# Six PSUM score banks of a two-pass attention, three and three against two and four

**Profiler page.** How to read it: one execution, slowest core, us unless ns; L and a number is a source line. 1 busy time by engine, 2 the same in 40 slices (tenths; PEclk the granted TensorE clock), 3 DMA queues, 4 the chain that set the end, 5 groups by cost and what they waited for, 6 DMA issues and landing times.

```text
span 2180.0 us, 37785 instructions; the slowest of 8 cores (2148.3 to 2180.0 us)
## 1 busy us (share of the span) xinstructions
PE 1753.8 (80%) x11440; PEld 750.6 (34%) x11490; DVE 1448.9 (66%) x2525; ACT 991.9 (46%) x1833; POOL 617.2 (28%) x366
## 2 busy tenths in 40 slices
PE   3997499999898999999999996636668877868755
PEld 1443144334333334334344432213223333333322
DVE  1347467777767767677767735884778787687762
ACT  0354267777767666676777771002322322322200
POOL 2000007999999988940000002220000000000000
PEclk9999599999999989999999998767879988989977
DMA  9888434665565658643433426442001103104131
GB/s 155 202 240 248 116 61 93 122 129 118 119 126 113 122 101 132 114 77 56 59 47 59 57 35 191 144 126 83 0 10 30 39 0 116 39 0 126 29 106 58
DMA packets 248058, 207.13 MB, mean 95 GB/s; under 512 B 193977, under 2 KB 214458, under 8 KB 247354
## 3 DMA queue, kind: packets, MB, share of 16 engines
q1 hardware_dynamic: 216762, 150.17, 29.9%
q0 software_dynamic: 31104, 54.54, 12.7%
HBM read 143.31 MB, written 52.96 MB: 90 GB/s over the span
## 4 chain that ended last, share of the span: by engine, by line
PE 53%; DVE 18%; issue 10%; DMA 8%; ACT 7%; SPq 2%; another core or an unknown queue 1%; DVEq 0%; ACTq 0%; POOL 0%; POOLq 0%
PE pss L453 9%; PE psc L530 7%; PE pss L1012 6%; DMA wst<-w_in 6%; PE pss L419 5%; PE pss L1029 5%; PE psm L536 5%; PE pss L461 5%; PE pss L473 3%; DVE acc L1153 3%; DVE h L1131 2%; PE psc L1029 2%; PE pss L435 1%; DVE mx L695 1%; ACT h L1079 1%
## 5 line engine op out<-in xcount | busy, mean ns | idle before, releaser
L610 ACT ACTIVATE pt<-pss 128x512 bf16<-128x512 f32 x1024 | 559.9, 596 | 264.9 <-PE pss L473 161.3
L695 DVE TENSOR_REDUCE mx<-pss 128x1 f32<-128x512 f32 (+4 forms) x688 | 380.9, 584 | 126.1 <-PE pss L419 71.4
L692 DVE TENSOR_REDUCE mx<-pss 128x1 f32<-128x512 f32 (+4 forms) x576 | 321.3, 583 | 156.5 <-PE pss L435 103.7
L1012 PE MATMUL pss<-xqt,w1q 128*128 128x512 bf16 x995 | 253.2, 412 | 107.5 <-DVE h L1131 105.4
L453 PE MATMUL pss<-qt,kt 64*128 64x512 bf16 x1024 | 286.6, 388 | 39.0 <-ACT pt L610 27.4
L419 PE MATMUL pss<-kt,qt 64*128 64x512 bf16 x1024 | 273.6, 391 | 24.2 <-DVE mx L695 16.0
L1079 ACT ACTIVATE h<-pss,cbi,cw 128x512 f32<-128x512 f32 x128 | 98.7, 777 | 419.6 <-PE pss L1012 353.8
L461 PE MATMUL pss<-mrow,sel 64*128 64x512 bf16 (+3 forms) x1392 | 258.9, 326 | 0.0
L1029 PE MATMUL pss<-w2s,xq 128*128 128x512 fp8e4 x768 | 218.5, 395 | 28.8 <-DVE y L1201 13.0
L799 POOL TENSOR_SCALAR wst<-wst 128x1024 f32<-128x1024 f32 x64 | 232.2, 3628 | 10.6 <-POOL wst L797 10.6
L536 PE MATMUL psm<-pt,onesb 128*64 128x512 bf16 x1024 | 202.7, 393 | 0.0
(11 more groups left out here) (168 smaller groups left out, 2323.4 us busy)
## 6 DMA issues: line engine op xcount, KB each, us to landing
wst<-w_in SPq DMA_DIRECT2D x64, 512.0 KB, 5.1
wst<-w_in POOLq DMA_DIRECT2D x64, 512.0 KB, 5.2
w2s<-w2q_d SPq DMA_DIRECT2D x32, 512.0 KB, 3.6
f_d<-fbuf SPq DMA_DIRECT2D x64, 192.0 KB, 2.1
cb<-f_d SPq DMA_DIRECT2D x64, 192.0 KB, 6.1
u_d<-pw SPq DMA_DIRECT2D x64, 192.0 KB, 6.0
xr<-x_in SPq DMA_DIRECT2D x16, 512.0 KB, 3.8
x_d<-xr SPq DMA_DIRECT2D x16, 512.0 KB, 2.6
```

What stands on the lines that cost most here:

```text
L610: e.activation(self.pt[:, o:o + 512], self.ebank(j), AF.Exp).then_inc(s["e_done"], 1)
L692: r = e.reduce_max(self.mx[:, o + c:o + c + 1], b[:, 0:k], axis=AX)
L695: r = e.reduce_max(self.mx[:, n:n + 1], b[:, k:512], axis=AX)
L1012: m = e.matmul(self.f1bank(f), self.w1q[:, kc * DH + hc * 128: kc * DH + hc * 128 + 128], self.xqt[:, kc * S + b * 512: kc * S + b * 512 + ...
```

**Timings so far.**

| what | value |
|---|---|
| time, median of 3 | 2243.78 us (2170.8 to 2255.85) |
| the profiled execution's own time | 2181.55 us |
| its span on the slowest core | 2180.0 us |
| TensorE matmul busy | 1753.8 us, 80% |
| VectorE busy | 1448.9 us, 66% |
| ScalarE busy | 991.9 us, 46% |
| GpSimd busy | 617.2 us, 28% |
| stretch 300 to 1200 us: TensorE, VectorE, ScalarE busy | 834.4, 639.0, 628.7 us |

**Computes.**

```python
Q = (x @ Wq.T).reshape(B, S, H, dk)
K = (x @ Wk.T).reshape(B, S, H, dk)
V = (x @ Wv.T).reshape(B, S, H, dk)
rel_idx = jnp.clip(pos[None, :] - pos[:, None], -32, 32) + 32
rel_k = rel_k_emb[rel_idx]
rel_v = rel_v_emb[rel_idx]
scores = jnp.einsum('bihd,bjhd->bhij', Q, K) * inv_sqrt_dk
scores = scores + jnp.einsum('bihd,ijd->bhij', Q, rel_k) * inv_sqrt_dk
attn = jax.nn.softmax(scores, axis=-1)
ctx = jnp.einsum('bhij,bjhd->bihd', attn, V)
ctx = ctx + jnp.einsum('bhij,ijd->bihd', attn, rel_v)
out = ctx.reshape(B, S, D) @ Wo.T + b_o
```

**Patch.** The first pass's banks become 0 and 1, ScalarE's become 2 to 5. Every wait on `mx` asks for one more maximum than before at the same bank number, every wait on `e_done` for one eviction less. The same instructions run in the same order.

```diff
     def rbank(self, j):
-        return self.bank(j % 3)
+        return self.bank(j % 2)
     def ebank(self, j):
-        return self.bank(3 + j % 3)
+        return self.bank(2 + j % 4)
...
     def pe_rel(self, e, pr, i):
-        if j >= 3:
-            e.wait_ge(s["e_done"], j - 2)
+        if j >= 4:
+            e.wait_ge(s["e_done"], j - 3)
...
     def pe_first(self, e, T):
-            if j >= 3:
-                e.wait_ge(s["mx"], j - 2)
+            if j >= 2:
+                e.wait_ge(s["mx"], j - 1)
...
     def pe_second(self, e, pr, u):
-            if j + hp >= 3:
-                e.wait_ge(s["e_done"], j + hp - 2)
+            if j + hp >= 4:
+                e.wait_ge(s["e_done"], j + hp - 3)
...
     # pe_window, pe_mrow and the one matmul of the weights' scale
-        e.wait_ge(s["e_done"], j - 2)
+        e.wait_ge(s["e_done"], j - 3)
```

**Forecast.** The prediction took TensorE's in-order stream to set the pace in attention, so added waits cost time. 62 + 34 + 15 - 30 = 81 us on 2181.6 us; it named 2258 us, range 2195 to 2335.

**Effect.** New time over old: 1.0181, so slower.

| what | before | after |
|---|---|---|
| median of 4 | 2209.74 us (2170.8 to 2255.85) | 2214.65 us (2212.28 to 2261.32) |
| ratio to before | 1 | 1.0181, 95% interval 1.0147 to 1.0215 |
| the profiled execution's own time | 2181.55 us | 2215.04 us |
| TensorE matmul busy | 1753.8 us | 1773.9 us |
| VectorE, ScalarE busy | 1448.9, 991.9 us | 1448.3, 987.8 us |

The medians hold executions in which one die ran at a lower clock; the ratio leaves these out and is the result: slower by 1.8%, about 39 us of the 2176 us that the kernel before takes without them. The forecast had 81 us.

What follows compares the result with a forecast made beforehand.

Steps and rivals of the forecast that it cites:

- steps with a band: First pass in attention: with two maxima banks, TensorE's second head waits 0.35 us longer in 176 band steps: 62 us lost.
- the other steps: First pass in attention: a wait for maxima of 0.1 us in each of the other 336 steps: 34 us lost.
- the row maximum: Around a pair's row maximum, where TensorE waits already: 0.5 us more in 31 places, perhaps 15 us lost.
- exps no longer waited for: TensorE's waits for exps at the scores' and window's matmuls: four exp banks save 30 of 37.3 us.
- the forecast's ceiling: Attention's listed waits, 26.9 and 10.4 us for exps and 13.2 for maxima, are nearly all a better split could remove.
- The rival, that VectorE has over a quarter of the stage idle and absorbs the lost bank: In attention TensorE's pauses merely move and only 30 us of exp waits go: 2150 us; chance of faster 0.05.

**Why the forecast had the direction and twice the size.**

The main cause of the measured 1.8% is the lost bank of VectorE's maxima. With two banks for the first pass and ScalarE still at three, the kernel took 84 us (3.86%) more than before; ScalarE's fourth bank gives 45 us of it back. That it is VectorE's reading that does not fit is shown by reading half of each bank: 131 us faster in the changed kernel, with two banks, and only 29 us faster in the kernel before, with three.

The forecast summed 62 us for steps with a band, 34 us for the other steps and 15 us around the row maximum, less 30 us for exps no longer waited for: 81 us, in a range of 2195 to 2335 us. (81 us on its 2181.6 is 2262.6; it named 2258.) Measured are 39 us and 2214.65. The mechanism, a loss at the maxima and a smaller gain at the exps, is right. The loss was taken too large and the gain too small, and both errors go the same way, so 2214.65 lies near the lower end of the range. The forecast's chance of 0.66 was for a loss of more than 2%; the measured 1.8% (1.5 to 2.2) lies at that line, mostly on the side that it gave 0.29.

The lengths of the steps, from the starts of the first pass's matmuls in the traces of core 4 (us), show where the time went. A step goes from one start of the first head to the next, so the step in which the second head waits for a bank is the one after the band. The core's difference is larger than the chip's 39 us: in the mean of all eight cores the stretch takes 1076.8 us before, 1166.9 with two maxima and three exp banks, and 1119.8 after the change, which is 90 us of loss and 47 of gain.

| stretch of attention | before | two maxima banks, three exp banks | the change, two and four |
|---|---|---|---|
| first 20 steps, first pass alone | 39.8 | 47.3 | 49.3 |
| 169 steps that follow a step with a band | 345.7 | 394.1 | 387.6 |
| 322 other steps | 648.5 | 688.0 | 654.3 |
| second pass alone, to the projection | 40.4 | 41.5 | 36.0 |
| sum | 1074.4 | 1170.8 | 1127.2 |

**The loss, 111 us against 84 by the run: each wait was taken too long.** The forecast let the second head wait 0.35 us longer behind each step with a band and 0.1 us longer behind each other step. It had read 0.45 us from one band step; in the band step shown of the changed kernel the second head leaves 0.66 us behind the first, so the wait is there. Its average is smaller: with the lost bank alone the gap from the first head's start to the second's grew by 43.6 us over the 169 steps behind a band (35.3 to 78.9), 0.26 us each, and by 21.3 us over the 322 others (46.3 to 67.6), 0.07 us each. That is two thirds to three quarters of what was forecast. In the table the steps behind a band grew by 48 us (forecast 62) and the others, which hold the row maximum, by 39 (forecast 49). This split hangs on where a step is taken to begin: counted between the starts of the second heads, the steps with a band grew by 62 us and the others by 26. Only their sum, 88 us, and the gaps do not hang on it, so no single term can be called the one that failed. The first 20 steps, 7.5 us, were left out of the forecast. With the bands issued right behind their scores the changed kernel took the same time (ratio 1.0189, 1.0122 to 1.0256, against 1.0181), so their place in the order is not shown to matter.

**The gain, 30 us against 45: mis-sized because it was read from the table of waits.** The forecast credited 30 of the 37.3 us of waits for exps that the table lists. The two heads' matmuls use two halves of TensorE's rows and run side by side: a pair that leaves together is one row of 0.39 us, one alone takes 0.38. "TensorEngine Tiling (Array Packing)" of the Trainium skill says under Key Properties that tiles operate independently and can execute in parallel, and the trace agrees. When the second head must wait, TensorE counts as busy with the first, and the wait shows only where it outlasts the first head's matmul. The kernel before listed 27.7 us of waits for exps there, while the second head started 118 us behind the first, summed over 512 steps; after the change that is 35 us. With the second head's wait put ahead of the first head in the kernel before, the same table listed 85.5 us. So the forecast's ceiling, that the listed waits are "nearly all that a better split could remove", was no ceiling: of waits for exps it had 37 us, and the fourth bank gave 45. The Trainium skill warns of this number as a measure of how close a kernel is to roofline: "matmul busy time (the `TensorMatrix` row) is a bad metric, because matmuls are pipelined" ("Perfetto Trace Analysis", the note ahead of its sections). This case agrees that it misleads, here because two heads overlap: busy time at the second pass's matmuls fell from 286.6 to 232.7 us with 1,024 matmuls in both, and at the first pass's rose from 273.6 to 324.4. The page's rows before, then after (busy us, mean ns, idle us before):

```profile
L453 PE MATMUL pss<-qt,kt 64*128 64x512 bf16 x1024 | 286.6, 388 | 39.0 <-ACT pt L610 27.4
L419 PE MATMUL pss<-kt,qt 64*128 64x512 bf16 x1024 | 273.6, 391 | 24.2 <-DVE mx L695 16.0
```

```profile
L419 PE MATMUL pss<-kt,qt 64*128 64x512 bf16 x1024 | 324.4, 391 | 77.5 <-DVE mx L695 52.3
...
L453 PE MATMUL pss<-qt,kt 64*128 64x512 bf16 x1024 | 232.7, 391 | 2.1 <-ACT pt L610 1.8
```

The mean of one is the same 391 ns as before for the first pass; its 51 us more of busy time are matmuls that run alone instead of side by side.

Part of the gain did not come through: a pair's second step of the second pass, where TensorE waited for exps, fell from 2.42 to 1.57 us in the mean (core 4), and in the step after it TensorE now waits at the product with the values for VectorE's division, 16.3 us in 31 places, none before; that step grew from 3.24 to 3.50 us.

**The rival, that VectorE has over a quarter of the stage idle and absorbs the lost bank,** fell: with the lost bank alone the kernel took 84 us more, though VectorE was idle for 29% of the stage before. Idle time on average is of no use to a ring that has to hand back both banks within one step. With half of the reading left out the change does pay: two and four is then 63 us faster than three and three (0.9579 against 0.9868).

Left open: how much of the 88 us belongs to the row maximum, for which the forecast had 15. The step at a pair's start grew from 2.09 to 3.00 us and the one after it fell from 2.69 to 2.37 in the run with the lost bank alone (means on core 4), about 18 us over 30 pairs by the trace; no run took it away.

**What to carry to other kernels.**

When banks move from one consumer's ring to another's, take the bare loop of the ring that shrinks first: matmul until the release, the consumer's time on all of its banks, and the way back. Here that is 1.91 us (0.48 + 1.29 + 0.15, read where both waits for maxima were put ahead of the first head's matmul), while before the change TensorE came back after 1.46 us in the step without a band that was read, and no average idle share of the consumer changes that. Read the ring that grows not by the table of waits but by the starts of paired matmuls: a pair that should be one row of x2 and 0.39 us and shows 0.55 or two rows holds a wait that the engine's busy time hides, its own or one that it took over from the pair ahead of it. And price a wait from its average over many steps, not from one: 0.45 us was read from one step here and taken as 0.35, and 0.26 was the mean.

**What the runs showed of the hardware that was not expected.**

In both places tried, the early start of one head of a pair was worth more than keeping the pair together. Holding the first head back until both could leave cost 28 us in the second pass of the kernel before (1.0128, 1.0084 to 1.0172) and 90 us in the first pass of the changed one (1.0594 against 1.0181), although the two matmuls then ran side by side in nearly every step (gaps of 118.6 us down to 6.1, and of 167 down to 10.4). In the first pass the traces show why. In the changed kernel (core 4) VectorE's maxima run on from 740.58 to 742.35 us without a break, past the second head's late start at 741.17, since the first head's bank is there to be read:

```profile
740.58 0.38 PE L419 MATMUL pss<-kt,qt 64*128 64x512 bf16 x1
740.58 1.77 DVE L695 TENSOR_REDUCE mx<-pss 128x1 f32<-128x288 f32 x3
...
741.17 0.37 PE L419 MATMUL pss<-kt,qt 64*128 64x512 bf16 x1 [0.22 <-DVE mx L695]
```

With the wait put ahead VectorE stands idle 0.62 us in each of the steps read. For ScalarE in the second pass this is not shown. A small part of both losses is the clock: from attention's start to 300 us core 0 was granted 0.62 and 0.51 of full speed, against 0.71 and 0.64 without the edit, at most 6 and 9 us (an estimate: the difference times some 69 us); from 300 to 1200 us all four had 0.98.
